# Bias of the aggregated messages added by VectorE, and finer waits between dense stages

### Which function is being tuned?

```python
h = _layernorm(x)                                   # 1250 nodes x 512
m_in = jnp.concatenate([h[src], edge_attr], axis=1)  # 20000 edges
m = jax.nn.relu(m_in @ W1.T + b1) @ W2.T + b2
agg = jax.ops.segment_sum(m, dst, num_segments=1250)
gi, gh = agg @ W_ih.T + b_ih, h @ W_hh.T + b_hh
r, z = sigmoid(i_r + h_r), sigmoid(i_z + h_z)
n = jnp.tanh(i_n + r * h_n)
x = x + h + batchnorm((1.0 - z) * n + z * h)
x0 = _layernorm(x)                                  # then, on x0:
# spatial attention (sq, sk, sv, so), temporal causal attention (tq, tk, tv, to),
# cross attention of the first on the second (cq, ck, cv, co), residual,
# layernorm, mlp 512 -> 2048 -> 512 (up0..up3, down), residual
```

### What does the change do?

The counts are kept on all 128 partitions, b2 is a column per feature block, and VectorE adds counts times b2 to each tile out of PSUM; ScalarE then makes the high half from that sum and VectorE the low half. The one-row products and their operands are gone. The gates r and z take their products with the state (`hh`) ahead of those with the messages (`ih`), and r waits for the messages per column chunk. `cq`, the first key tiles of `ck` and `down` wait inside their products for the blocks of the input that come last; `tq` no longer waits for `cq`'s low halves.

```diff
         @block.tensor
         def _(pe):
-            def f_gemm(name, units, start_waits):
+            def f_gemm(name, units, start_waits, input_waits=None):
                 for s, v in start_waits:
                     pe.wait_ge(s, v)
...
                         todo = [(x, u, k, s, r) for x, u in pairs for k in range(KD)
                                 for s, r in ((0, 0), (0, 1), (1, 0))]
                         for m, (x, u, k, s, r) in enumerate(todo):
+                            if u == "down3" and s == r == 0:
+                                pe.wait_ge(f_lo, LOWS["up3"][0] + (k + 1) * NC + NC)
                             mm = pe.matmul(bank[3 + b][0:P, :], x(s, k, bass.ds((2 * i + b) * P, P)),
                                            slot(u)[:, r, k, :], start=(m == 0), stop=(m == len(todo) - 1))
                         mm.then_inc(t_mm, 1)
...
                     pe.wait_ge(f_act, g0 + m + 1)
                     for k in range(KD):
                         for s, r in ((0, 0), (0, 1), (1, 0)):
-                            pe.matmul(bank[m % 3][:, 0:w], slot("w2")[:, s, k, i * 128:(i + 1) * 128],
-                                      split(4)[:, r, k, n0:n0 + w], start=(k == 0 and s == 0 and r == 0), stop=False)
-                    if m == 0:
-                        pe.wait_ge(c_s, 2)
-                    for s, r in ((0, 0), (0, 1), (1, 0)):
-                        mm = pe.matmul(bank[m % 3][:, 0:w], b2h[:, s, i * 128:(i + 1) * 128], cnth[:, r, n0:n0 + w],
-                                       start=False, stop=(s == 1))
+                            mm = pe.matmul(bank[m % 3][:, 0:w], slot("w2")[:, s, k, i * 128:(i + 1) * 128],
+                                      split(4)[:, r, k, n0:n0 + w], start=(k == 0 and s == 0 and r == 0),
+                                           stop=(k == KD - 1 and s == 1))
                     mm.then_inc(f_mm, 1)
-            for gate in "rz":
-                pe.wait_ge(w_split, SPLIT_AT["hh" + gate])
-                f_gemm(gate, [("ih" + gate, 6), ("hh" + gate, 3)], [(f_lo, f_split("M"))])
+            f_gemm("r", [("hhr", 3), ("ihr", 6)], [],
+                   lambda u, k, c: [LOWS["M"][0] + (c + 1) * KD + NC] if u == "ihr" and k == 0 else [])
+            f_gemm("z", [("hhz", 3), ("ihz", 6)], [])
             pe.wait_ge(w_split, SPLIT_AT["hhn"])
             g0 = F_TILES["n"][0]
...
                 if n == "s":
                     f_gemm_as_split("sq", x)
                 else:
-                    pe.wait_ge(f_lo, f_split({"t": "cq", "c": "to"}[n]))
                     pe.wait_ge(w_split, SPLIT_AT[n + "k" if n == "c" else n + "q"])
                 if n == "t":
                     f_gemm(n + "q", [(n + "q", x)], [])
...
                 n0, w = CH[c]
                 pe.wait_ge(f_act, F_TILES[name][0] + i * NC + c + 1)
                 for k in range(KD):
+                    if name == "ck" and i == 0 and k >= KD - 2:
+                        pe.wait_ge(f_lo, LOWS["to"][0] + k * NC + c + 1 + NC)
                     for s, r in ((0, 0), (0, 1), (1, 0)):
                         mm = pe.matmul(bank[c][:, 0:w], slot(name)[:, s, k, i * 128:(i + 1) * 128],
                                        operand(xp, r, k, n0, w), start=(k == 0 and s == 0 and r == 0),
...
             queries_keys(ATT[0], "xn")
             attention(0, ATT[0], "xn")
             f_gemm("so", [("so", 5)], attention_over(0) + [(w_split, SPLIT_AT["so"])])
-            f_gemm("cq", [("cq", 1)], [(f_lo, f_split("so")), (w_split, SPLIT_AT["cq"])])
+            f_gemm("cq", [("cq", 1)], [], low_of("so"))
             queries_keys(ATT[1], 3)
             pe.wait_ge(pool_c, 12)
...
             for i in range(1, 4):
                 f_gemm(f"up{i}", [(f"up{i}", 6)], [(w_split, SPLIT_AT[f"up{i}"])])
             t_gemm("down", [(lambda s, k, n, i=i: wide[s][:, 4 * i + k, n], f"down{i}") for i in range(4)],
-                   [(f_lo, f_split("up3")), (w_split, SPLIT_AT["down3"])])
+                   [(f_lo, f_split("up2")), (w_split, SPLIT_AT["down3"])])
         @block.scalar
...
             for c, (n0, w) in enumerate(CH):
                 for k in range(KD):
                     act.activation(split(4)[:, 0, k, n0:n0 + w], cols(5)[:, k, n0:n0 + w], ACT.Copy).then_inc(ag_hi, 1)
-                if c == 0:
-                    act.wait_ge(b2_ld, 16)
-                    act.activation(cnth[:, 0, :], cntr, ACT.Copy).then_inc(c_hi, 1)
-                    act.activation(b2h[:, 0, :], b2f, ACT.Copy, scale=SG).then_inc(c_hi, 1)
-            g0, l0 = F_TILES["M"][0], LOWS["M"][0]
             for c, (n0, w) in enumerate(CH):
                 for i in range(KD):
                     m = c * KD + i
-                    act.wait_ge(f_mm, g0 + m + 1)
-                    act.wait_ge(f_lo, l0 + m + 1)
-                    act.activation(t32[:, m % 3, 0:w], bank[m % 3][:, 0:w], ACT.Identity, bias=0.0, scale=1.0 / SG)
-                    act.activation(page_of(6)(0, i, n0, w), bank[m % 3][:, 0:w], ACT.Identity, bias=0.0,
+                    act.wait_ge(m_sum, m + 1)
+                    act.activation(page_of(6)(0, i, n0, w), m32[:, m % 3, 0:w], ACT.Copy,
                                    scale=1.0 / SG).then_inc(f_act, 1)
             for gate, p, b in (("r", 5, 0), ("z", 7, KD)):
...
                     at = cols(5)[:, :, nodes(base, j)]
                     dve.scalar_tensor_tensor(out=at, in0=bank[2][:, 0:KD * P].rearrange("p (k n) -> p k n", k=KD),
                                              scalar=1.0 / SG, in1=at, op0=ALU.mult, op1=ALU.add)
-                    dve.tensor_tensor(cntr[:, nodes(base, j)], bank[5][0:1, 0:P], cntr[:, nodes(base, j)],
+                    dve.tensor_tensor(counts[:, nodes(base, j)], bank[5][:, 0:P], counts[:, nodes(base, j)],
                                       ALU.add).then_inc(s_add, 1)
             dve.wait_ge(win_io, 32)
...
                     dve.wait_ge(ag_hi, c * KD + k + 1)
                     dve.tensor_tensor(split(4)[:, 1, k, n0:n0 + w], cols(5)[:, k, n0:n0 + w],
                                       split(4)[:, 0, k, n0:n0 + w], ALU.subtract).then_inc(ag_lo, 1)
-                if c == 0:
-                    dve.wait_ge(c_hi, 2)
-                    dve.tensor_tensor(cnth[:, 1, :], cntr, cnth[:, 0, :], ALU.subtract).then_inc(c_s, 1)
-                    dve.scalar_tensor_tensor(out=b2h[:, 1, :], in0=b2f, scalar=SG, in1=b2h[:, 0, :], op0=ALU.mult,
-                                             op1=ALU.subtract).then_inc(c_s, 1)
-            for c, (n0, w) in enumerate(CH):
-                for i in range(KD):
-                    m = c * KD + i
-                    dve.wait_ge(f_act, F_TILES["M"][0] + m + 1 + NC)
-                    dve.tensor_tensor(page_of(6)(1, i, n0, w), t32[:, m % 3, 0:w], page_of(6)(0, i, n0, w),
-                                      ALU.subtract).then_inc(f_lo, 1)
+            g0, l0 = F_TILES["M"][0], LOWS["M"][0]
+            M_TILE = [(c, i) for c in range(NC) for i in range(KD)]
+            for m in range(KD * NC + 1):
+                if m < KD * NC:
+                    c, i = M_TILE[m]
+                    n0, w = CH[c]
+                    dve.wait_ge(f_mm, g0 + m + 1)
+                    dve.wait_ge(f_lo, l0 + m + 1)
+                    dve.scalar_tensor_tensor(out=m32[:, m % 3, 0:w], in0=counts[:, n0:n0 + w], scalar=b2s[:, i:i + 1],
+                                             in1=bank[m % 3][:, 0:w], op0=ALU.mult, op1=ALU.add).then_inc(m_sum, 1)
+                if m:
+                    c, i = M_TILE[m - 1]
+                    n0, w = CH[c]
+                    dve.wait_ge(f_act, g0 + m + NC)
+                    dve.scalar_tensor_tensor(out=page_of(6)(1, i, n0, w), in0=m32[:, (m - 1) % 3, 0:w], scalar=1.0 / SG,
+                                             in1=page_of(6)(0, i, n0, w), op0=ALU.mult, op1=ALU.subtract).then_inc(f_lo, 1)
             dve.wait_ge(bn_sd, 1)
             link(dve.reciprocal(bns[:, 0, :], bns[:, 0, :]))
...
```

More of the change, by code:

```diff
@@ L73 @@
                   ("ns_w", 4), ("ns_b", 4), ("nt_w", 4), ("nt_b", 4), ("cq_b", 4), ("ck_b", 4),
-                  ("nm_w", 4), ("nm_b", 4), ("m1_b", 16), ("rb1", 1)]:
+                  ("nm_w", 4), ("nm_b", 4), ("m1_b", 16), ("b2", 4), ("rb1", 1)]:
     VEC[_name] = (sum(n for _, n in VEC.values()), _n)
 NV = sum(n for _, n in VEC.values())
-ROW = {"b1": 0, "b2": 1, "cv": 2, "cout": 3, "m2": 4}
+ROW = {"b1": 0, "cv": 1, "cout": 2, "m2": 3}
 def program(nc, a, out):
@@ L130, in program @@
         bsum = sb("bsum", [128, 12], F32)
+        b2s = sb("b2s", [128, KD], F32)
         bns = sb("bns", [128, 3, KD], F32)
@@ L204, in program @@
         all16 = page[4][0:P, 5064:5128].bitcast(F16)
[L206 to L209, removed]
+        counts = scratch[:, 1000:1000 + N]
+        m32 = page[7][:, 0:NC * 512].rearrange("p (c n) -> p c n", c=NC)
         shift = mx[:, 0, :]
@@ L282, in program @@
         agg_done = sem("agg_done")
```

(17 more changed lines are left out.)

### Where does the old version spend its time?

The page is one execution under the profiler, slowest core; times in us unless marked ns, Lnnn a source line. Parts: engine busy times, 40 slices in busy tenths (PEclk is TensorE's granted clock), DMA queues, the critical chain, the costliest instruction groups (busy, mean ns, idle before and its releaser), DMA issues.

```text
span 1897.8 us, 42002 instructions
## 1 busy us (share of the span) xinstructions
PE 1687.6 (89%) x14704; PEld 1111.6 (59%) x14704; DVE 1126.5 (59%) x1870; ACT 831.9 (44%) x1476; POOL 1038.9 (55%) x1100
## 2 busy tenths in 40 slices
PE   3699999989998798999998988888789999989998
PEld 2366666635556455666654556674456666644565
DVE  6556666641347666888842557773568888687200
ACT  2233333332114536666754346562156666554300
POOL 5666666562424705888882027773258888596000
PEclk9799999989998799999999999998899999999999
DMA  4466666711002411212221013323212122221000
GB/s 117 137 174 178 175 177 176 175 45 28 22 1 99 137 48 30 56 35 50 51 61 35 21 35 72 67 56 126 60 29 56 38 48 56 88 85 39 5 22 27
DMA packets 81722, 139.31 MB, mean 73 GB/s; under 512 B 31387, under 2 KB 38845, under 8 KB 80676
## 3 DMA queue, kind: packets, MB, share of 16 engines
q1 hardware_dynamic: 41330, 80.76, 16.7%
q0 software_dynamic: 35840, 41.15, 8.3%
q10 hardware_dynamic: 4384, 15.11, 2.2%
HBM read 93.16 MB, written 12.80 MB: 56 GB/s over the span
## 4 chain that ended last, share of the span: by engine, by line
PE 68%; DVE 17%; DMA 5%; issue 4%; ACT 4%; SPq 1%; POOL 1%; DVEq 0%; ACTq 0%; POOLq 0%
PE twin L829 13%; PE twin L1153 8%; DVE mxs L2049 6%; PE twin L914 6%; PE twin L1181 6%; PE twin L864 6%; PE twin L1121 5%; PE twin L1093 4%; PE twin L920 4%; PE twin L937 3%; PE twin L1246 3%; DMA pages<-pages 3%; PE twin L990 2%; DVE pages L2041 2%; PE twin L962 2%
## 5 line engine op out<-in xcount | busy, mean ns | idle before, releaser
L2049 DVE TENSOR_REDUCE mxs<-twin 125x1 f32<-125x500 f32 (+2 forms) x544 | 328.8, 640 | 95.2 <-PE twin L1121 94.4
L1153 PE MATMUL twin<-pages 128*125 128x500 f16 (+7 forms) x1312 | 317.9, 340 | 41.7 <-DVE pages L2041 35.5
L829 PE MATMUL twin<-pages,slots 128*128 128x500 f16 (+1 forms) x1584 | 292.9, 348 | 17.6 <-DVE pages L1710 4.9
L769 POOL TENSOR_TENSOR pages<-scratch,pages 125x500 f16<-125x500 f32 (+1 forms) x237 | 265.2, 1125 | 18.0 <-ACT pages L1551 3.4
L740 POOL DMA_INDIRECT pages<-proj_d,turns x160 | 198.8, 1243 | 108.7 <-PE twin L920 56.9
L829 PEld LDWEIGHTS twin<-pages,slots 128*128 x1584 | 157.1, 99 | 153.3 <-issue 35.3
L767 POOL CAST pages<-scratch 125x500 f16<-125x500 f32 x181 | 108.4, 599 | 247.3 <-ACT scratch L1546 246.9
L1121 PE MATMUL twin<-pages 128*125 128x500 f16 (+3 forms) x624 | 179.2, 347 | 35.9 <-DVE mxs L2049 18.0
L1710 DVE TENSOR_TENSOR pages<-scratch,pages 128x500 f16<-128x500 f32 (+3 forms) x120 | 86.9, 728 | 156.6 <-ACT pages L1357 152.7
L1416 ACT ACTIVATE pages<-twin 125x1024 f16<-125x1024 f32 x80 | 81.9, 1023 | 202.1 <-PE twin L920 202.1
L1153 PEld LDWEIGHTS twin<-pages 128*125 128x125 f16 (+1 forms) x1312 | 130.6, 136 | 55.2 <-issue 31.2
(11 more groups left out here) (232 smaller groups left out, 2826.4 us busy)
## 6 DMA issues: line engine op xcount, KB each, us to landing
pages<-pages SPq DMA_DIRECT2D x144, 156.2 KB, 3.0
pages<-in_eaT SPq DMA_DIRECT2D x40, 250.0 KB, 5.2
stage<-in_m1T SPq DMA_DIRECT2D x16, 256.0 KB, 6.2
stage<-in_m2T SPq DMA_DIRECT2D x16, 256.0 KB, 2.6
pages<-pages SPq DMA_DIRECT2D x12, 317.4 KB
turns<-pages SPq DMA_DIRECT2D x12, 317.4 KB
stage<-in_wihT SPq DMA_DIRECT2D x12, 256.0 KB, 2.7
stage<-in_whhT SPq DMA_DIRECT2D x12, 256.0 KB, 2.7
```

The costliest lines, as they stand in the source:

```text
L769: pool.tensor_tensor(exps16(x, n, w, 1), exps32(x, n, w), exps16(x, n, w, 0), ALU.subtract).then_inc(p_low, 1)
L829: mm = pe.matmul(bank[c][:, 0:w], slot(u)[:, s, k, bass.ds(i * 128, 128)], operand(xp, r, k, n0, w), start=(m == 0), stop=(m == len(todo) ...
L1153: mm = pe.matmul(o, l, r, start=(m == 0), stop=(m == len(todo) - 1), skip_group_check=True)
L2049: dve.tensor_reduce(mxs[:, par, t:t + len(pieces), k0 // 500], b[0:P, 0:len(pieces) * w].rearrange("p (a n) -> p a n", a=len(pieces)), AX. ...
```

### How long did it take before?

| | |
|---|---|
| time, median of 3 | 1894.07 us (1892.33 to 1897.04) |
| profiled execution | 1899.56 us, span 1897.8 us |
| TensorE busy | 1687.6 us, 89% of the span |
| VectorE busy | 1126.5 us, 59% |
| ScalarE busy | 831.9 us, 44% |
| GpSimd busy | 1038.9 us, 55% |
| share of the chain that ended last | PE 68%, DVE 17%, DMA 5%, issue 4%, ACT 4% |
| mean granted TensorE clock | 0.966 |
| TensorE idle before line 1093 (key tiles) | 3.0 us, of it 2.5 us ended by DVE line 2153 (low half of `to`) |
| line 967 (one-row products) | 36 matmuls, 8.4 us busy, 338 ns each |
| line 1873, 1884 (low halves) | 0.42 to 0.98 us each, most 0.66 to 0.88 us |
| first ten products of line 829 (from 437.84) | about 0.42 us apart, later 0.22 us |

### What happened to the run time?

The edit saved 1.2% of the run time.

The changed kernel takes 1870.57 us (median of 4, 1867.63 to 1873.46) against 1893.61 us before (median of 4, 1892.33 to 1897.04): 23.0 us less by the medians. The ratio is 0.9875, 95% interval 0.9852 to 0.9899, that is 19 to 28 us. The profiled execution has a span of 1871.1 us, TensorE busy 1671.8 us (89%), mean granted clock 0.971.

What follows compares the result with a forecast made beforehand. TensorE was taken to bound the kernel, through successive matmuls in dense stages and idle time between them. Savings of 7.5 + 1.5 + 1 + 3.7 + 3.2 + 2.2 + 3.2 = 22.3 us gave 1872 us, range 1866 to 1880.

Steps and rivals of the forecast that it cites:

- One-row products, forecast 7.5 us: Message stage: removing its 36 one-row products, three to a tile, takes 7.5 us off the chain of waits.
- Addition hidden behind the tiles: Message stage: VectorE's two operations of 0.4 to 0.9 us should hide beside a tile of 2.6 us (1.4 narrow).
- The feared case: Message stage: VectorE falls behind, TensorE waits about 2 us a tile, waits inside loops add more: 1900 us; slower 0.01.
- Gates, forecast 1.5 us of pause and 1 of clock: Before the gates: state products first remove 1.5 us idle; perhaps 1 of 2 us lost to slow first products returns.
- cq and tq, forecast 3.7 and 3.2 us: Cross and temporal query projections: waits of 4.0 and 3.4 us fall to some tenths, saving 3.7 and 3.2 us.
- ck, forecast 2.2 us passed on to the end: Cross key: loses most of its 2.5 us wait, say 2.2 us, with gains expected to reach the end.
- every transfer behind a gap moves with the tile that issues it: After each gap: the tile ending before it starts what follows, transfers too, so gains should pass to the end.
- down, forecast 3.2 us: Last stage: its 3.4 us wait shrinks by 3.2 us, as 36 products per tile need only earlier pieces.

### Why was the prediction right, and where its steps were not?

The forecast was 1872 us (1866 to 1880), faster; measured were 1870.57 us, 23.0 us less than before, where the sum of terms said 22.3. The main cause stands: TensorE was the bound in the dense stages, and both the one-row products and the pauses between stages lay on its path. With VectorE's bias addition alone the kernel took 1879.84 us against 1896.18 (message stage 27.8 us instead of 36.4); with the new order of the gates and the finer waits alone it took 1882.65 us. That the sum came within 1 us is luck: the total hides errors that cancel. A wait priced at 2.2 us gave nothing and another gave 1.1 us less than priced, while two terms gave 1.9 us more together and some 4 us came from a place that was not in the sum.

Stretches in us, from the chains and timelines of the profiled executions. "Bias alone" is the kernel before with VectorE's addition; "waits alone" is the kernel before with the new gate order and all finer waits; "bias and gates" is the changed kernel with the waits of cq, tq, ck and down put back (1878.48 us):

| | before | bias alone | waits alone | bias and gates | changed |
|---|---|---|---|---|---|
| message stage | 36.4 | 27.8 | 36.1 | 27.8 | 27.8 |
| pause before the gates | 1.5 | 2.1 | 0 | 0 | 0 |
| gates r and z | 103.4 | 103.4 | 101.6 | 101.5 | 101.5 |
| so, cq, tq | 84.9 | 84.9 | 78.0 | 84.9 | 78.0 |
| first key tile of tk to start of `to` | 240.9 | 235.6 | 240.2 | 235.7 | 236.6 |
| start of `to` to first cross score | 49.2 | 48.4 | 47.6 | 47.9 | 48.0 |
| last 252 products of up2 and up3, to start of down | 48.9 | 48.4 | 46.7 | 48.4 | 46.3 |
| down | 105.5 | 103.8 | 103.6 | 103.8 | 103.6 |

The rows of before and changed differ by 28.9 us, the profiled spans by 26.7 (1897.8 and 1871.1), the medians by 23.0. Between rows and spans lie stretches that have no row: in the changed kernel's trace the message stage began 1.7 us later (between 399.6 and 402.2 us in the six kernels with the addition, though their code up to it is the same but for the one added load), and the end of the gates to the start of so took 1.3 us longer.

The idle time of TensorE ahead of cq, tq and down in the kernel before, by its timeline (in brackets):

```profile
1000.65 5.66 PE L829 MATMUL twin<-pages,slots 128*128 128x500 f16 x18 [2.77 <-DVE pages L1710]
...
1030.00 6.20 PE L829 MATMUL twin<-pages,slots 128*128 128x500 f16 x33 [2.11 <-DVE pages L1710]
...
1786.63 7.04 PE L864 MATMUL twin<-pages 128*125 128x512 f16 x24 [2.10 <-DVE pages L1710]
```

The terms of the forecast, one by one:

- **One-row products, forecast 7.5 us: right in mechanism, 8.5 measured (36.37 to 27.82).** The three products of a wide tile took 0.73 us on the chain, but a tile takes 0.84 us less without them (3.37 us from tile to tile before, 2.53 now). A product with one row costs about what a full one does: 0.24 us from one to the next on the chain in a wide tile against 0.22 for the 128-row products (338 ns mean against 357 ns by their records, which overlap). The Trainium skill, "TensorE: Matmul & The Clock Gate", section "Why this matters for your kernels", says that a 32-row matmul takes the time of a 128-row one; this trace agrees for one row.
- **Addition hidden behind the tiles: right.** TensorE waited 0.5 us for a bank in the stage, once. The feared case, VectorE falling behind, did not come up.
- **Gates, forecast 1.5 us of pause and 1 of clock: 1.5 and 1.9.** The state products first took the pause away, and all of the low clock came back with it (gates 103.4 to 101.5 us). It follows the pause, not the one-row products: with the bias by VectorE and the pause kept, the granted clock was 0.62 in the 4 us behind the pause; with one-row products and no pause it was 1.00.
- **cq and tq, forecast 3.7 and 3.2 us: the sum of 6.9 us is what was measured, by terms that were wrong.** The pauses were read as the distance between two pieces of the chain, 4.0 and 3.4 us. Those pieces held 132 matmuls of 144: the last narrow tile was missing from them. The timeline gives 2.8 and 2.1 us of idle time. The rest, 2.0 us, is nearly all the low clock behind the pause at cq, which the forecast left out at this place: the 144 products of cq took 27.2 us, those of tq 25.6.
- **ck, forecast 2.2 us passed on to the end: this step failed, 0 measured.** The idle time of 2.5 us ahead of ck went, but TensorE's wait for the first operands of the cross attention grew from 9.8 to 12.3 us. A reload of x, 2500 KB, is issued when stage `to` ends and shares the DMA engines with those operands; they landed 26.2 us after the reload's issue before, 26.0 in the changed kernel and 25.9 to 26.4 in four others, whatever ck did. With the reload cut to its last 120 columns the 12.3 us of waiting vanished, and then putting the wait at ck back made the first cross score 3.7 us later (41.0 against 37.3 us after the start of `to`), where with the reload it made no difference (47.9 and 48.0 us). The claim that every transfer behind a gap moves with the tile that issues it was true of its issue and not of its end. The Trainium skill, "Trainium Kernel Development and Optimization", section "Key Constraints", states that DMAs issued from the SP, ACT and POOL queues run on the same 16 DMA engines and interleave; the reload was issued by ScalarE, the operands by SyncE, and this case agrees.
- **down, forecast 3.2 us: 2.1 measured.** The distance of 3.4 us held a last narrow tile here as well; the idle time was 2.1 us, and the stretch ahead of down shrank from 48.4 us (with the waits put back) to 46.3. The kernel before also shows 1.9 us of low clock behind this pause (down took 105.5 us), but of the three other kernels with the same pause only one does (105.5 us; the others 103.8), so that part is not certain in every execution.
- **Not forecast: about 4 us in the temporal attention.** It goes with the addition in every trace (234.4 to 236.6 us in six kernels against 240.2 and 240.9 in the two with one-row products). About half of it lies at the load of the attention's first operands (2.9 us against 3.9 and 4.25) and right behind it, most of the rest at the transfer ahead of `to` (9.4 to 10.1 us against 12.0 and 11.25); in both places a fetch of instructions falls into the transfer with one-row products and not without them. Putting b2's row and its load back changed nothing of this (234.4 us). Why it moves was not settled.

The terms as measured, against a sum of 22.3 us, are 8.5 + 3.4 + 6.9 + 0 + 2.1 = 20.9 us, and with the temporal attention some 25; the measured interval is 19 to 28.

### What carries over to other kernels?

Before a distance between two pieces of a chain is called a pause, compare the number of instructions in the piece with what the stage must have, and take the idle time from the timeline. A pause of TensorE of 1.5 to 2.8 us can cost nearly 2 us more in low clock behind it, so small waits between dense stages can be worth more than their length, though not at every place, and at some places in one trace and not in another. A gap ahead of a stage whose successor waits for a transfer yields nothing as long as that transfer ends with another, larger one: look for what else is on the DMA engines, and who issued it and when.

### What did the runs show of the hardware that was not expected?

- The low clock after a pause is not a matter of the pause's length alone. It came behind 1.5 and 2.1 us before the gates (both traces with that pause) and behind 2.8 us at cq (granted clock 0.60 in the 4 us behind it, and 0.57 to 0.66 in the three other traces with that pause), but in none of four traces behind 2.1 us at tq (1.00). At down it came behind 2.1 us in the kernel before (0.57) and in one of the kernels without the reload (0.57), and not with the bias addition alone, nor with the bias addition and the gates (1.00). Behind 2.5 us at ck it did not come in the kernel before or with the bias addition alone (1.00), and came in two others (0.60 and 0.63). These figures are means over the 4 us behind the pause. The Trainium skill, "TensorE: Matmul & The Clock Gate", section "What's actually happening", says that the window of the activity monitor, which sets the engine's clock, runs freely and does not reset when a kernel starts. By that the same pause may fare differently; the differing clock at down and ck agrees, and no run here shows that this is the cause.
- Beside one reload of 2500 KB from another queue, six operand transfers of 156 KB each took 13.1 to 17.7 us from the last issue to landing, and TensorE waited 7.8 to 12.3 us for them. In the two kernels without the reload nothing waited for them, and the first cross score came 10.7 and 6.9 us earlier.
